# Attention kernel on one Trainium2 core: one PSUM bank moved from the plain scores to the transposed scores

## The chip, the cores and the metric

The kernel runs on one core of a Trainium2 chip. The metric is the device time of one execution in microseconds (us). TensorE appears in the rows as PE (matmuls) and PEld (weight loads), VectorE as DVE, ScalarE as ACT, GpSimd as POOL, SyncE as SP.

## What is computed

One transformer layer on 2048 tokens of width 512, cut to what matters here:

```python
xn = layernorm(x)
q, k, v = split(xn @ w_qkv.T)                  # 16 heads of 32
scores = (q @ k.T) / sqrt(32)
scores = where(causal, scores, min)
attn = softmax(scores) @ v
x = x + attn @ w_o.T + down(gelu(gate(xn)) * up(xn))
```

Projections are done as three matmuls on operands split in two (`mm3`, L47).

## The kernel before

There are three stages, one after the other: normalise and project q and k; attention; output projection and feed forward. The change is in `attention` (L312). It works through 8 pairs of heads. The names below are used throughout.

**Plain scores, or units.** For the softmax, the largest score of each query row is needed. `scores` (L808) makes a tile of plain scores, 128 queries by up to 512 keys, with one matmul (L815) into one bank of `p_s`. VectorE reduces it to a maximum: L744 for a full tile, L740 for a tile that crosses the diagonal (a custom operation and a short read of its accumulator). There are 80 units to a pair of heads, 640 in all. In the text, u1 to u8 are the units of one group.

**Turned maxima.** When a chunk of 512 query rows has all its maxima, GpSimd splits them in three (L624 to L632), and `turn_max` (L819) turns them into rows with four small matmuls (L825) into a bank of the same `p_s`. ScalarE copies them into rows of `q_stack` (L665). The next transposed scores then come out with the maximum subtracted.

**Transposed scores.** `scores_t` (L830) makes 128 keys by up to 512 queries with one matmul (L843); a tile on the diagonal gets a second small matmul that adds the mask (L852). ScalarE takes its exponential (L681) into one of 16 buffers of `e_sb`. In the text, T1 to T8 are the transposed scores of one group, and exp1 to exp8 their exponentials.

**Products.** `product_v` (L855) multiplies the exponentials with the values (L869) into `p_o`, 32 matmuls for a whole group. GpSimd adds the exponentials in pairs (L608), and `row_sums` (L875) turns the totals into row sums (L881). ScalarE copies `p_o` out (L693) at the end of a chunk.

**PSUM.** There are eight banks. `p_v` has two and `p_st3` one: the three rotate for transposed scores, and, before that, for the projected values (`values`, L57, copied out at L704 and L706). `p_s` has four, which rotate over units and turned maxima in the order of the list `ring` (L379 to L383). `p_o` has one.

**What waits for a bank.** A transposed score x waits until exponential x-3 is done (L840); the projected values v wait until values v-3 are copied (L908). A unit or a turned maximum waits until the one four places back in the ring has been reduced or copied (`bank_free`, L800).

**The order on TensorE** is written out by hand (L899 to L951). First come the value projections of the token tiles 2 to 15; behind each of the tiles 5 to 14 stand four units. Then come four rounds of two units and two transposed scores (the lead), and 80 groups k = 0 to 79. A group has its eight transposed scores (those of four steps ahead) with the units between them, then a turned maximum where one is due, the row sums of the group before (if it was not a diagonal one), the products, and the last unit. For a group whose transposed scores are off the diagonal the first part is

    T1 T2 T3 u1 u2 T4 u3 T5 u4 T6 u5 u6 T7 u7 T8

and for a diagonal one, with M for the mask matmuls,

    T1 T2 M M u1 u2 u3 T3 T4 M M u4 T5 T6 M M u5 u6 T7 T8 M M u7 turned-maximum

This first part, from T1 to the first matmul of the row sums or products, is called the score part below. Group 0 has 16 units, groups 1 to 72 have eight, and the last seven have none. Ten groups make up one pair of heads, so the pattern of a group is given by its class, k modulo 10. The scores of classes 1, 4, 8 and 9 are diagonal; each of these groups ends its score part with a turned maximum. In classes 0, 1, 3 and 6 ScalarE copies `p_o` out between exp3 and exp4.

Of the kernel before, what the change touches and what calls it, by code (L numbers as in the profile page):

```python
# [20 lines left out]
F32 = mybir.dt.float32  # L21
# [8 lines left out]
P = 128  # L30
# [7 lines left out]
W = 512  # L38
# [4 lines left out]
V_FIRST = 2  # L43
# [13 lines left out]
def values(nc, out, tt, xn_hi, xn_lo, wv_hi, wv_lo):  # L57

    t = slice(tt * P, (tt + 1) * P)
    for kt in range(KT):  # L60
        last = mm3(nc, out, xn_hi[:, kt, t], xn_lo[:, kt, t], wv_hi[:, kt, :], wv_lo[:, kt, :], kt == 0, kt == KT - 1)
    return last
# [249 lines left out]
def attention(nc, qk_scratch, v_scratch, sum_scratch, rsum_scratch, wo_t, wo_sb, attn_t, xn_hi, xn_lo, e_sb, wv_hi, wv_lo, p_v,  # L312
# [9 lines left out]
    GS = 4  # L322
    LEAD = 4
    PH = 1
    ST_BUFS = 3
    E_BUFS = 16
    S_BUFS = 4
    UNITS_GROUP = 8
    UNITS_FIRST = (20, 12)
    UNITS_AHEAD = 56  # L330
# [79 lines left out]
    with ExitStack() as ctx:  # L410
# [24 lines left out]
        recip = sb("recip", [P, W], F32)  # L435

        masked_scores = recip[:, :].bitcast(BF16).rearrange("p (b w) -> p b w", b=2)
        p_st3 = ctx.enter_context(nc.psum_tensor("p_st3", [P, W], F32))
        p_s = ctx.enter_context(nc.psum_tensor("p_s", [P, S_BUFS, W], F32))
        p_o = ctx.enter_context(nc.psum_tensor("p_o", [P, 2, HALF], F32))  # L440

# [33 lines left out]


        def bank_st(x):
            return p_v[:, x % ST_BUFS, :] if x % ST_BUFS < V_FIRST else p_st3[:, :]

        def attn_rows(p, a, qc):  # L480
            cols = slice((p // 2) * S + qc * W, (p // 2) * S + (qc + 1) * W)
# [179 lines left out]
        def _(act):  # L661
            def max_row(p, r):
                act.wait_ge(max_turned, turn_index[p, r] + 1)
                for a in range(2):
                    nc.scalar.activation(q_stack[p % PB][a][ROWS:P, r * W:(r + 1) * W],  # L665
                                         p_s[(2 + a) * D:(3 + a) * D, slot[p, r] % S_BUFS, :],
                                         ACT.Copy).then_inc(max_rows, 1)

            def exps(x):
                g, heads = piece(x)  # L670
                if g >= NSTEP:
                    return
                w = W - STEPS[g % NS][2]
                act.wait_ge(st_ready, x + 1)
                if x >= E_BUFS:
                    old = piece(x - E_BUFS)[0]
                    act.wait_ge(pv_done, old + 1)
                    act.wait_ge(pool_summed, used_up(old, (x - E_BUFS) % PIECES))
                    if STEPS[old % NS][1] == 4 * STEPS[old % NS][0]:
                        act.wait_ge(rows_done, old // GS + 1)  # L680
                nc.scalar.activation(e_sb[:, x % E_BUFS, 0:w], bank_st(x)[:, 0:w], ACT.Exp,  # L681
                                     scale=SCALE).then_inc(exp_done, 1)
# [17 lines left out]
            def value_out(v):  # L700
                act.wait_ge(v_projected, v + 1)
                if v >= 2:
                    act.wait_ge(v_stored[v % 2], 16 * (v // 2))
                nc.scalar.activation(o_sb[:, v % 2, :, :].rearrange("p b w -> p (b w)"), bank_st(v), ACT.Copy).then_inc(v_out, 1)  # L704
                for i in range(PB):
                    nc.scalar.activation(v_stack[i][:, v, :, :],  # L706
                                         bank_st(v)[:, 2 * i * D:2 * (i + 1) * D].rearrange("p (a d) -> p a d", a=2),
                                         ACT.Copy).then_inc(v_placed[i], 1)
# [19 lines left out]
        def _(dve):  # L728
# [3 lines left out]
            def unit_max(n):  # L732
# [3 lines left out]
                if b == i // 4:  # L736
                    m = MASKED_UNITS.index(n)
                    if m >= 2:
                        dve.wait_ge(maxed, MASKED_UNITS[m - 2] + 1)
                    nc.vector.tensor_tensor_reduce(out=masked_scores[:, m % 2, 0:w], in0=p_s[:, slot[n] % S_BUFS, 0:w],  # L740
                                                   in1=score_mask[:, W - w:], scale=1.0, scalar=NO_MAX, op0=ALU.add,
                                                   op1=ALU.max, accum_out=part).then_inc(maxed, 1)
                else:
                    nc.vector.reduce_max(part, p_s[:, slot[n] % S_BUFS, 0:w], AX.X).then_inc(maxed, 1)  # L744

# [53 lines left out]
        def _(pe):  # L799
            def bank_free(n):  # L800

                before = ring[n - S_BUFS] if n >= S_BUFS else None
                if before in turn_index:
                    pe.wait_ge(max_rows, 2 * turn_index[before] + 2)
                elif before is not None:
                    pe.wait_ge(maxed, before + 1)

            def scores(n):  # L808
# [3 lines left out]
                if u < 2:  # L812
                    pe.wait_ge(qk_loaded[p % PB][a], 96 * (p // PB + 1))
                bank_free(slot[n])
                nc.tensor.matmul(p_s[:, slot[n] % S_BUFS, 0:w], q_stack[p % PB][a][0:ROWS, i * P:(i + 1) * P],  # L815
                                 k_stack[p % PB][a][0:ROWS, b * W:b * W + w], start=True, stop=True
                                 ).then_inc(scored, 1)

            def turn_max(p, r):  # L819

                n = slot[p, r]
                pe.wait_ge(max_split, p * TC + r + 1)
                bank_free(n)
                for t in range(W // P):
                    last = nc.tensor.matmul(p_s[2 * D:P, n % S_BUFS, t * P:(t + 1) * P],  # L825
                                            max_cols[:, 4 * r + t, :, :].rearrange("p a d -> p (a d)"), ident[:, :],
                                            start=True, stop=True)
                last.then_inc(max_turned, 1)

            def scores_t(x):  # L830
# [6 lines left out]
                if kt == 0:  # L837
                    pe.wait_ge(max_rows, 2 * turn_index[p, qc] + a + 1)
                if x >= ST_BUFS:
                    pe.wait_ge(exp_done, x - ST_BUFS + 1)  # L840
                else:
# [61 lines left out]
            for v in range(V_FIRST, TT):  # L903
                if v == TT - 1:
                    for t in TURNS[-1]:
                        turn_max(*t)
                if v >= ST_BUFS:
                    pe.wait_ge(v_placed[1], v - ST_BUFS + 1)  # L908
                values(nc, bank_st(v), v, xn_hi, xn_lo, wv_hi, wv_lo).then_inc(v_projected, 1)
# [416 lines left out]
def layer(nc, x, x_t, wqkv_t, wo_t, gate_p, up_p, gate_up_s, down_p, down_s, out_t):  # L1326
    qk_scratch = nc.dram_tensor("qk_scratch", (2, 2, H, S), F32).ap()
    v_scratch = nc.dram_tensor("v_scratch", (S, NH, D), F32).ap()
    sum_scratch = nc.dram_tensor("sum_scratch", (NH, S), F32).ap()
    rsum_scratch = nc.dram_tensor("rsum_scratch", (NH, S), F32).ap()  # L1330
    xn_lo_scratch = nc.dram_tensor("xn_lo_scratch", (P, KT, S), F32).ap()
    with (nc.sbuf_tensor("xn_hi", [P, KT, S], F32R) as xn_hi, ExitStack() as ctx_wo):


        xn_lo_at = nc.sbuf_base
        xn_lo = ctx_wo.enter_context(nc.sbuf_tensor("xn_lo", [P, KT, S], F32R))
        acc_at = nc.sbuf_base
        acc = ctx_wo.enter_context(nc.sbuf_tensor("acc", [P, KT * S], F32))
        e_sb = nc.alloc_sbuf_tensor_at("e_sb", [P, KT * S], F32, offset=xn_lo_at)
        wv_hi = nc.alloc_sbuf_tensor_at("wv_hi", [P, KT, H], F32R, offset=acc_at)  # L1340
        wv_lo = nc.alloc_sbuf_tensor_at("wv_lo", [P, KT, H], F32R, offset=acc_at + 4 * KT * H)
        with nc.psum_tensor("p_v", [P, V_FIRST, W], F32) as p_v, nc.semaphore("v_projected") as v_projected:
            norm_and_project(nc, x, wqkv_t, qk_scratch, xn_lo_scratch, xn_hi, xn_lo, wv_hi, wv_lo, p_v, v_projected)
            wo_sb = ctx_wo.enter_context(nc.sbuf_tensor("wo_sb", [P, KT, H], F32))
            attention(nc, qk_scratch, v_scratch, sum_scratch, rsum_scratch, wo_t, wo_sb, acc, xn_hi, xn_lo, e_sb, wv_hi,
                      wv_lo, p_v, v_projected)
        project_and_feed_forward(nc, x_t, xn_lo_scratch, gate_p, up_p, gate_up_s, down_p, down_s,
                                 xn_hi, xn_lo, wo_sb, acc, out_t)
# [39 lines left out]
```

## Time and profile before

| | us |
|---|---|
| three runs, median (lowest to highest) | 1845.94 (1842.21 to 1846.26) |
| the profiled execution, its own time | 1843.35 |
| its span | 1841.5 |
| projection of q and k | 0 to about 110 |
| value projection | about 110 to 175 |
| attention groups 0 to 79 | 179.6 to 731 |
| output projection and feed forward | 735 to 1841 |

Over the span TensorE is busy 1795.3 us, VectorE 1117.0, ScalarE 702.6 and GpSimd 735.1. A matmul of 512 columns is shown with some 390 ns, but starts 0.23 us behind the one before it: the records overlap, so TensorE's busy share hides short waits, and starts are what is to be compared. In merged rows ("x6") the first number is the start of the first and the second runs to the end of the last.

### The profile page before, as it was taken

What the parts mean: (1) busy time and instruction counts of PE and PEld (TensorE: products, weight loads), DVE (VectorE), ACT (ScalarE), POOL (GpSimd) and SP (SyncE); (2) the same over time, 40 slices, a digit from 0 to 9 for tenths busy, and PEclk for the clock granted to TensorE, in tenths of its full rate; (3) what the DMA queues carried; (4) which work ended last, traced back from release to release, by engine and by line L of the source; (5) the groups of instructions that cost most, each with busy time, mean ns of one, the idle gap of its engine ahead of it and who ended that gap; (6) DMA issues with size and microseconds to landing.
All of it is one profiled execution on the core that took longest, in us unless ns stands there. A gap on an engine that the chain in (4) does not pass through costs nothing.

```text
span 1841.5 us, 28867 instructions
## 1 busy us (share of the span) xinstructions
PE 1795.3 (97%) x10496; PEld 1349.4 (73%) x10496; DVE 1117.0 (61%) x1708; ACT 702.6 (38%) x1151; POOL 735.1 (40%) x736
## 2 busy tenths in 40 slices
PE   7989999999999997999999999999999999999998
PEld 6867666566566563478888888888888888888887
DVE  5416666666666663447665675676666567566654
ACT  3313665665665664022332232333222323223222
POOL 1431778778778777012222212222222222222221
PEclk9999999999999999999999999999999999999999
DMA  8775042242242200521101101100110110110002
GB/s 279 222 214 155 9 101 59 52 101 60 52 101 61 50 17 2 216 69 35 33 2 34 34 0 34 34 23 11 34 34 0 34 34 1 34 34 0 1 1 92
DMA packets 73105, 108.59 MB, mean 59 GB/s; under 512 B 24704, under 2 KB 44784, under 8 KB 69360
## 3 DMA queue, kind: packets, MB, share of 16 engines
q1 hardware_dynamic: 73008, 107.34, 21.5%
q8 instruction: 56, 0.92, 0.2%
q14 instruction: 41, 0.34, 0.1%
HBM read 74.04 MB, written 29.59 MB: 56 GB/s over the span
## 4 chain that ended last, share of the span: by engine, by line
PE 60%; DVE 0%; issue 0%
PE p_gate L50 6%; PE p_up L50 6%; PE p_up L49 6%; PE p_gate L49 6%; PE p_up L51 6%; PE p_gate L51 6%; PE p_out L50 6%; PE p_out L49 6%; PE p_out L51 6%; PE p_out L1316 1%; PE p_gate L1316 1%; PE p_up L1316 1%; DVE acc L1246 0%
## 5 line engine op out<-in xcount | busy, mean ns | idle before, releaser
L1158 POOL TENSOR_SCALAR poly<-poly 128x1024 f32<-128x1024 f32 (+1 forms) x65 | 71.4, 1099 | 838.4 <-ACT poly L1120 838.4
L608 POOL TENSOR_TENSOR e_sum<-e_sb 128x512 f32<-128x512 f32 (+1 forms) x256 | 303.8, 1215 | 89.2 <-PE p_o L881 80.1
L744 DVE TENSOR_REDUCE max_part<-p_s 128x1 f32<-128x512 f32 x384 | 241.2, 684 | 56.1 <-PE p_s L815 54.9
L681 ACT ACTIVATE e_sb<-p_v 128x512 f32<-128x512 f32 (+3 forms) x427 | 216.6, 553 | 132.7 <-PE p_v L843 72.8
L1221 DVE SCALAR_TENSOR_TENSOR inter<-inter,gate 128x1024 f32<-128x1024 f32 (+1 forms) x65 | 78.6, 1209 | 248.2 <-ACT inter L1126 247.4
L815 PE MATMUL p_s<-k_stack,q_stack 96*128 96x512 f32 (+3 forms) x640 | 217.3, 394 | 3.1 <-DMA k_stack<-qk_scratch 2.7
L740 DVE CUSTOM_DVE_ANT_0 recip<-p_s,score_mask 128x128 bf16<-128x128 f32 (+3 forms) x256 | 119.8, 487 | 153.7 <-PE p_s L815 151.5
L1119 ACT ACTIVATE gate<-p_gate 128x1024 f32<-128x1024 f32 (+1 forms) x65 | 66.0, 1015 | 354.2 <-PE p_gate L51 354.2
L49 PE MATMUL p_gate<-xn_hi,w_hi 128*128 128x512 f32 x512 | 199.6, 390 | 0.0
L50 PE MATMUL p_gate<-xn_lo,w_hi 128*128 128x512 f32 x512 | 199.2, 389 | 0.0
L51 PE MATMUL p_gate<-xn_hi,w_lo 128*128 128x512 f32 x512 | 199.2, 389 | 0.0
L49 PE MATMUL p_up<-xn_hi,w_hi 128*128 128x512 f32 x512 | 199.2, 389 | 0.0
L50 PE MATMUL p_up<-xn_lo,w_hi 128*128 128x512 f32 x512 | 199.2, 389 | 0.0
L51 PE MATMUL p_up<-xn_hi,w_lo 128*128 128x512 f32 x512 | 199.2, 389 | 0.0
L49 PE MATMUL p_out<-i_hi,w_hi 128*128 128x512 f32 x504 | 196.1, 389 | 0.0
L50 PE MATMUL p_out<-i_lo,w_hi 128*128 128x512 f32 x504 | 196.1, 389 | 0.0
L51 PE MATMUL p_out<-i_hi,w_lo 128*128 128x512 f32 x504 | 196.1, 389 | 0.0
L1161 POOL TENSOR_TENSOR poly<-poly,gate 128x1024 f32<-128x1024 f32 (+1 forms) x65 | 178.0, 2738 | 5.4
L843 PE MATMUL p_v<-q_stack,k_stack 128*128 128x512 f32 (+3 forms) x427 | 159.5, 398 | 8.1 <-ACT e_sb L681 5.0
L815 PEld LDWEIGHTS p_s<-k_stack,q_stack 96*128 96x128 f32 x640 | 116.1, 190 | 48.6 <-issue 28.9
L869 PE MATMUL p_o<-e_sb,v_stack 128*32 128x256 f32 (+1 forms) x2304 | 147.4, 370 | 0.0
L1241 DVE TENSOR_TENSOR acc<-acc,p_out 128x2048 f32<-128x2048 f32 x63 | 143.7, 2281 | 3.3 <-PE p_out L51 3.3
(144 smaller groups left out, 3079.0 us busy)
## 6 DMA issues: line engine op xcount, KB each, us to landing
q_stack<-qk_scratch SPq DMA_DIRECT2D x48, 256.0 KB, 6.8
k_stack<-qk_scratch SPq DMA_DIRECT2D x48, 256.0 KB, 7.4
qk_scratch<-out_hi SPq DMA_DIRECT2D x32, 256.0 KB, 2.7
qk_scratch<-out_lo SPq DMA_DIRECT2D x32, 256.0 KB, 3.3
scales<-in_gate_up_s SPq DMA_DIRECT2D x128, 64.0 KB, 2.3
xn_lo_scratch<-xn_lo SPq DMA_DIRECT2D x4, 1024.0 KB, 5.2
v_scratch<-o_sb SPq DMA_DIRECT2D x16, 256.0 KB, 2.5
xn_lo<-xn_lo_scratch SPq DMA_DIRECT2D x1, 4096.0 KB, 16.9
```

The lines of the kernel that those rows point to most:

```text
L49: nc.tensor.matmul(out, w_hi, x_hi, start=first, stop=False)
L50: nc.tensor.matmul(out, w_hi, x_lo, start=False, stop=False)
L51: return nc.tensor.matmul(out, w_lo, x_hi, start=False, stop=last)
L608: nc.gpsimd.tensor_tensor(here, other, e_sb[:, (g * PIECES + a) % E_BUFS, 0:W - q0], ALU.add).then_inc(pool_summed, 1)
L681: nc.scalar.activation(e_sb[:, x % E_BUFS, 0:w], bank_st(x)[:, 0:w], ACT.Exp, scale=SCALE).then_inc(exp_done, 1)
L740: nc.vector.tensor_tensor_reduce(out=masked_scores[:, m % 2, 0:w], in0=p_s[:, slot[n] % S_BUFS, 0:w], in1=score_mask[:, W - w:], scale=1.0 ...
L744: nc.vector.reduce_max(part, p_s[:, slot[n] % S_BUFS, 0:w], AX.X).then_inc(maxed, 1)
L815: nc.tensor.matmul(p_s[:, slot[n] % S_BUFS, 0:w], q_stack[p % PB][a][0:ROWS, i * P:(i + 1) * P], k_stack[p % PB][a][0:ROWS, b * W:b * W + ...
L843: last = nc.tensor.matmul(bank_st(x)[:, 0:W - q0], k_stack[p % PB][a][:, kt * P:(kt + 1) * P], q_stack[p % PB][a][:, qc * W + q0:(qc + 1) ...
L869: last = nc.tensor.matmul(p_o[(2 * a + h) * D:(2 * a + h + 1) * D, 0, first - h * HALF:], v_stack[p % PB][:, kt, a, :], e_sb[:, (g * PIECE ...
L1161: nc.gpsimd.tensor_tensor(part_of(poly, h, parts), part_of(poly, h, parts), part_of(gate, h, parts), ALU.mult).then_inc(poly_done, 1)
L1241: nc.vector.tensor_tensor(here, here, p_out[:, :, :], ALU.add).then_inc(added, 1)
```

## The change

Transposed scores and projected values rotate over four banks instead of three; units and turned maxima over three instead of four.

```diff
@@ -322,9 +322,9 @@
     LEAD = 4
     PH = 1
-    ST_BUFS = 3
+    ST_BUFS = 4
     E_BUFS = 16
-    S_BUFS = 4
+    S_BUFS = 3
     UNITS_GROUP = 8
@@ -435,7 +435,7 @@
-        p_st3 = ctx.enter_context(nc.psum_tensor("p_st3", [P, W], F32))
+        p_st34 = ctx.enter_context(nc.psum_tensor("p_st34", [P, ST_BUFS - V_FIRST, W], F32))
         p_s = ctx.enter_context(nc.psum_tensor("p_s", [P, S_BUFS, W], F32))
@@ -475,7 +475,7 @@
         def bank_st(x):
-            return p_v[:, x % ST_BUFS, :] if x % ST_BUFS < V_FIRST else p_st3[:, :]
+            return p_v[:, x % ST_BUFS, :] if x % ST_BUFS < V_FIRST else p_st34[:, x % ST_BUFS - V_FIRST, :]
```

So transposed score x waits for exponential x-4, values v for the copies of values v-4, and a unit or turned maximum for the one three places back in the ring. The order of the instructions on every engine stays as it was.

## Rows read from the trace of the kernel before

**Rows 1.** Busy time by stretch: value projection, ten groups (one pair's worth).

```profile
core 0: us, PE busy (x) PEld busy (x) DVE busy (x) ACT busy (x) POOL busy (x), PEclk, DMA share, GB/s
110.00:175.00 65.00, 57.04 (x245) 45.44 (x243) 22.55 (x65) 15.77 (x52) 19.11 (x26) 0.95 0.66 174
...
390.40:459.34 68.94, 67.48 (x641) 42.23 (x642) 45.01 (x117) 42.99 (x92) 55.62 (x73) 1.00 0.34 70
```

**Rows 2.** Waits from 175 to 735 us: us in total, times, longest us.

```profile
PEld p_v L843 <- ACT e_sb L681: 43.5, 161, 0.8
...
PEld p_st L843 <- ACT e_sb L681: 21.8, 82, 0.7
...
PEld p_s L815 <- DVE max_part L744: 4.6, 16, 0.4
```

**Rows 3.** Timeline of PE, score part of group 32 (class 2): start us, us.

```profile
403.47 0.63 PE L843 MATMUL p_v<-q_stack,k_stack 128*128 128x512 f32 x2
...
404.62 0.43 PE L843 MATMUL p_v<-q_stack,k_stack 128*128 128x512 f32 x1
404.89 0.40 PE L815 MATMUL p_s<-k_stack,q_stack 96*128 96x512 f32 x1
...
405.87 0.64 PE L815 MATMUL p_s<-k_stack,q_stack 96*128 96x512 f32 x2
...
406.58 0.46 PE L815 MATMUL p_s<-k_stack,q_stack 96*128 96x512 f32 x1
406.88 0.40 PE L843 MATMUL p_v<-q_stack,k_stack 128*128 128x512 f32 x1
407.21 0.42 PE L881 MATMUL p_o<-e_sum,ones 128*32 128x256 f32 x4
```

**Rows 4.** Timelines of the weight loads, VectorE and ScalarE in the same group 32.

```profile
406.53 0.19 PEld L815 LDWEIGHTS p_s<-k_stack,q_stack 96*128 96x128 f32 x1 [0.24 <-DVE max_part L744]
...
404.59 3.68 DVE L744 TENSOR_REDUCE max_part<-p_s 128x1 f32<-128x512 f32 x6
...
403.90 1.08 ACT L681 ACTIVATE e_sb<-p_v 128x512 f32<-128x512 f32 x2 [1.27 <-PE p_v L843]
```

**Rows 5.** Group 33 (class 3): ScalarE's copy and exp4, then T8 and the products.

```profile
412.37 0.62 ACT L693 ACTIVATE o_sb<-p_o 128x512 f32<-128x512 f32 x1
412.85 0.63 ACT L681 ACTIVATE e_sb<-p_st 128x512 f32<-128x512 f32 x1
...
414.11 0.42 PE L843 MATMUL p_v<-q_stack,k_stack 128*128 128x512 f32 x1
414.46 0.85 PE L869 MATMUL p_o<-e_sb,v_stack 128*32 128x256 f32 x12
```

**Rows 6.** Group 39 (class 9, diagonal): last scores, turned maximum, and VectorE's maxima.

```profile
454.79 0.71 PE L815 MATMUL p_s<-k_stack,q_stack 96*128 96x512 f32 x2
...
455.90 0.41 PE L825 MATMUL p_s<-ident_bf,max_cols 128*64 128x128 bf16 x4
...
453.04 3.68 DVE L744 TENSOR_REDUCE max_part<-p_s 128x1 f32<-128x512 f32 x6
```

**Rows 7.** Group 35 (class 5): TensorE waits for GpSimd's sums; GpSimd's own start.

```profile
430.65 0.30 PE L881 MATMUL p_o<-e_sb,ones 128*32 128x128 f32 x2 [0.46 <-POOL e_sum L608]
...
422.25 4.45 POOL L608 TENSOR_TENSOR e_sum<-e_sb 128x512 f32<-128x512 f32 x4 [1.59 <-PE p_o L881]
```

**Rows 8.** Value projection, one step: four units, their maxima, the next values.

```profile
158.64 1.09 PE L815 MATMUL p_s<-k_stack,q_stack 96*128 96x512 f32 x4
...
159.07 2.48 DVE L744 TENSOR_REDUCE max_part<-p_s 128x1 f32<-128x512 f32 x4 [0.96 <-PE p_s L815]
...
159.57 0.40 PE L49 MATMUL p_v<-wv_hi,xn_hi 128*128 128x512 f32 x1
```

**Rows 9.** Value projection, early: the values that wait for ScalarE's copies.

```profile
128.33 0.50 PE L49 MATMUL p_st<-wv_hi,xn_hi 128*128 128x512 f32 x1 [0.89 <-ACT v_stack L706]
...
134.06 0.76 PE L815 MATMUL p_s<-k_stack,q_stack 96*128 96x128 f32 x3 [2.65 <-DMA k_stack<-qk_scratch]
135.54 0.80 PE L49 MATMUL p_v<-wv_hi,xn_hi 128*128 128x512 f32 x1 [0.72 <-ACT v_stack L706]
```

**Rows 10.** Busy time and granted clock (PEclk) in the stretch of group 0 at half clock.

```profile
185.50:189.00 3.50, 3.50 (x22) 1.58 (x22) 3.25 (x6) 1.20 (x2) 3.50 (x6) 0.51 0.01 2
```

## The prediction

> **What bounds the kernel now.** I read the busy times by stretch first. In ten groups of attention TensorE is shown busy for 67.48 of 68.94 us, VectorE for 45, ScalarE for 43 and GpSimd for 56 [rows 1]. No engine but TensorE is near its limit over a whole period, so the change matters only where TensorE waits for a bank, and these waits are short. The list of waits says for what: its weight loads waited 243 times, 65.3 us in all, for an exponential (a bank of transposed scores), but only 16 times, 4.6 us, for a maximum (a bank of plain scores) [rows 2]. By this list the change takes a bank from a place with little waiting to one with much. But the 65.3 us are not recoverable time: the load of a matmul can lie under the matmul before it, and what counts is the start of the next matmul. And the 4.6 us say nothing of how close the other 624 units came to waiting. So I went through one score part of each class by its timelines, in starts.
>
> **The margin of the units.** Group 32 (class 2, all units 512 wide), in us from T1 at 403.47. VectorE starts its first maximum at 1.12 and the six take 3.68, so one takes 0.69 and they follow each other at (3.68 - 0.69) / 5 = 0.60; max1 to max4 end at 1.81, 2.41, 3.01 and 3.61 [rows 4]. With four banks u7 waits for max3: its load starts at 3.06, 0.05 behind it [rows 4], and its matmul at 3.11; T8 comes at 3.41, the row sums at 3.74 [rows 3]. With three banks u4 waits for max1, u5 for max2, u6 for max3 and u7 for max4. Where a load has waited, the next matmul comes 0.34 behind the load's start (406.53, then 406.88 [rows 3, 4]) instead of 0.23. The new chain:
> - T4 and T5 wait for nothing; u4 loads at 1.86, u5 at 2.46, u6 at 3.06; u7 at 3.66 (its natural place behind T7 is 3.63).
> - T8 at 3.66 + 0.34 = 4.00, the row sums 0.33 later at 4.33. That is **0.59 us later** than now.
> VectorE is not delayed: while u4's bank is reused it still has two tiles queued. Its pace of 0.60 sets TensorE's. The fourth bank of transposed scores gives nothing here, since u7 and not an exponential is in front of T8.
>
> **The gain of the transposed scores.** Group 33 (class 3) is the other extreme: its units are 128, 256 and 384 wide, VectorE is quick with them, and ScalarE copies `p_o` out between exp3 and exp4 [rows 5]. From T1 at 410.49, exp4 runs from 2.36 to 2.99, and exponentials follow at 0.48 (two take 1.08, one 0.60 [rows 4]). T7 waits for exp4 now, and T8 follows at 3.62, products at 3.97 [rows 5]. With four banks T8 waits for exp4, at 3.04, and the products follow 0.43 behind: 3.47, **0.50 us earlier**.
>
> **The other classes**, by the same two rules (a bank is free 0.05 behind the end of its maximum or exponential, the next matmul 0.34 behind a load that waited), each with its own widths. Class 0 +0.29: u7 is bound by max4 at 3.67. Class 6 +0.38. Class 7 +0.25 and class 5 +0.41: two units of 256 or 384 bring VectorE forward. In the diagonal classes three units stand together and transposed scores are narrower. Four banks end the wait of T6 for exp3, now 0.25 us, but the turned maximum at the end then waits for max5 instead of max4. In group 39, from T1 at 451.96, max5 ends at 1.08 + 4 x 0.60 + 0.69 = 4.17, and the turned maximum, now at 3.94, could not start before 4.3 [rows 6] (it takes some 0.1 more than a unit to follow): +0.37. In the others of this kind: class 1 +0.03, class 4 -0.21, class 8 -0.07.
>
> Twice GpSimd is in the way. In class 5, from the second pair on, TensorE waits for GpSimd's sums already: 0.46 us of idle in group 35 (0.72 us against the same group of the first pair, where nothing is normalised) [rows 7]. GpSimd's chain started from a row sum two groups back, so it doesn't move with this score part, and +0.41 disappears in it: 0 there. In class 9 TensorE waits some 0.13 for GpSimd, so +0.24 is left of 0.37.
>
> **Sum over the groups with units** (1 to 72; eight of classes 1 and 2, seven of the others; of class 5 only the first pair's counts): 7 x 0.29 + 8 x 0.03 + 8 x 0.59 - 7 x 0.50 - 7 x 0.21 + 0.41 + 7 x 0.38 + 7 x 0.25 - 7 x 0.07 + 7 x 0.24 = 2.0 + 0.2 + 4.7 - 3.5 - 1.5 + 0.4 + 2.7 + 1.8 - 0.5 + 1.7 = **+8.0 us**.
>
> **The rest.** Groups 73 to 78 have no units and only gain: 0.50 for each off the diagonal (73, 76, 77), 0.3 for 74; 75 and 78 wait for GpSimd. That is **-1.8**. In the lead T4 to T8 come one exponential sooner (-0.4); group 0, whose 14 units already run at VectorE's pace, gives back 0.6 at its end: **+0.2**. In the value projection four units stand in a row. Now the fourth follows at 0.23; the next values come at 159.57. With three banks it waits for the first maximum, at 159.07 + 0.69 = 159.76: its load starts at 159.81 and the values at 160.15, 0.58 later [rows 8]. There are nine such steps (one of the ten has a wait for a load in it); four have a narrow first unit, another clock or a queue in front of VectorE, with 0.25 to 0.75. The last is followed by the turned maxima, which cost about the same. Together **+5.3**. The fourth bank helps at two places there: values that waited for ScalarE's copies, 0.89 and 0.72 us idle [rows 9]. The first gain is eaten by the load of `k_stack` at 134.06, which doesn't depend on it; the second is 135.54 against about 134.65: **-0.9**.
>
> Sum: 8.0 - 1.8 + 0.2 + 5.3 - 0.9 = **+10.8 us**. Nothing behind attention is touched: TensorE fills the rest by itself. The profiled execution took 1843.35, which gives 1854.2; its median is 1845.94, 2.6 higher, which gives 1856.7. The four times lie around 1844.4, so I say **1855**.
>
> **Bounds.** For a wait of a unit, no row shows it three places back. The cheapest value is that only the load is late and the next matmul follows as now (0.23 behind): 0.1 less for each group whose u7 waits and for each value step, together some 4 us less. The dearest is that each of the four waiting units of a group adds its own 0.11: for the 36 groups off the diagonal with wide units up to 0.2 each, 7 more. In the unit groups the gain in class 3 could be nothing if u5 to u7 wait too: 3.5 more. So +6 to +19; I take the chain, whose every step has a row.
>
> **A rule on the pages.** The Trainium skill, "Perfetto Trace Analysis", section Matmuls, lets independent matmuls rotate through the banks so that their emptying overlaps. It doesn't say how to split them; by the rows, the bank belongs where the time of emptying (0.60 against 0.48) is longer.
>
> **Rivals.**
> 1. *The exponentials decide.* If VectorE were ahead of the units by more than I read, only the gains would be left: T8 no longer held by exp4 or exp5, which is 0.50 in classes 3 and 6, about 0.3 in class 0, the 0.1 to 0.2 of classes 2, 5 and 7, and 0.25 in each diagonal class. 7 x (0.5 + 0.5 + 0.3 + 0.5 + 1.0) = 20 us, less what GpSimd holds back, and the 5.3 of the value projection goes too: about 1830. It decides from the point where a maximum takes under (3.06 - 1.12) / 4 = 0.49 instead of 0.60. For it stand 65.3 against 4.6 us of waits [rows 2]; against it the 0.60 between maxima and that max4 ends 0.5 behind u7's present start [rows 4]. 5 in 100.
> 2. *A wash.* TensorE's losses in class 2 and gains in class 3 balance, as group lengths shift where GpSimd waits (it is busy 56 of 69 us [rows 1]) and where value steps are covered by ScalarE's waits for its stores. Then within 3.7 us of 1845.9. 17 in 100.
> 3. *The clock falls.* Group 0, where units go at VectorE's pace, is where the granted clock was at half (0.51, 1.2 GHz) for 3.5 us [rows 10]. The other groups have 1.00 [rows 1]. If a longer score part brought the same into one group of every ten, half of 3.4 us each is lost: 8 x 1.7 = 14 more, 1869. [...] 5 in 100. The Trainium skill, "TensorE: Matmul & The Clock Gate", section "A second HAM failure mode: psum-queue depth-cycling", tells of this pattern, a clock that goes up and down as short waits for banks recur; no row here shows it outside group 0.
>
> **Numbers.** Forecast 73 in 100, with its own range of 1849 to 1862. Rival 1 and 3 of the 17 of rival 2 make up "faster" (8), 13 of rival 2 and 4 of the forecast's lower end "same" (17), the rest "slower" (75). About 0.2% (3.7 us) is what can be told from no change. Faster than that 0.08, within it 0.17, slower 0.75. The range for 8 in 10: 1845 to 1863.
>
> **What would show it.** TensorE's waits for a maximum should grow from 16 to about 200 and those for an exponential fall below 100. Group 32's row sums should come at 4.3 from its T1, group 33's products at 3.5, and ten groups should take about 70 us instead of 68.94. Value steps should be 0.6 longer. If ten groups take under 68.9, the chain of maxima is wrong; if the clock's row falls below 1.00 inside attention, rival 3 is right.

## The result, and the profile after

The changed kernel takes 1852.33 us in the median of five runs (1850.55 to 1853.22), against 1843.66 us for the kernel before (1842.21 to 1846.26, now also five runs). The ratio is 1.0046 with a 95% interval of 1.0035 to 1.0058: slower by 8.7 us. The forecast was 1855 with 1845 to 1863 around it, from a sum of +10.8.

The waits of TensorE's weight loads in the kernel after, from 175 to 742 us (us in total, times, longest us), answer to [rows 2]. The row of L825 is a wait of the matmul itself, for a turned maximum:

```profile
PEld p_s L815 <- DVE max_part L744: 47.2, 148, 0.7
...
PEld p_st L843 <- ACT e_sb L681: 7.7, 18, 0.8
...
PE p_s L825 <- DVE max_part L744: 7.0, 29, 0.4
...
PEld p_v L843 <- ACT e_sb L681: 4.9, 14, 0.4
PEld p_s L815 <- DVE max_part L740: 4.5, 22, 0.3
```

Weight-load waits for an exponential went from 243 (65.3 us) to 32 (12.6 us); those for a maximum from 16 (4.6 us) to 170 (51.7 us). By these waits alone the change would have saved 5.6 us, and with the waits at the matmuls themselves (7.3 us before, 11.2 after) still 1.7. It cost 8.7, so the list of waits is no balance. My reading is that two waits of the same length are not worth the same, since one can lie partly under a running matmul; no run here takes this apart, but the lightened kernels below give a size: there 51 us less of the loads' waits for exponentials, with 9 more for maxima, made the groups 22.4 us shorter.

Where the time went is read from stretches cut at the same instruction in both traces. Groups 1 to 72, those with eight units, take 495.54 us before and 504.37 after. The row of that stretch, the kernel before and then the kernel after (us, then busy us and count of PE, PEld, DVE, ACT and POOL, granted clock, DMA share, GB/s):

```profile
190.66:686.20 495.54, 485.72 (x4611) 304.02 (x4610) 324.98 (x841) 309.74 (x663) 391.34 (x509) 1.00 0.29 62
```

```profile
190.10:694.47 504.37, 491.94 (x4611) 306.66 (x4610) 323.27 (x841) 310.70 (x663) 392.48 (x510) 1.00 0.28 61
```

That is +8.8. The clock is 1.00 in both. The other stretches between the same instructions: up to T1 of the lead +0.4 (175.39 and 175.82), lead and group 0 -1.0 (15.27 and 14.28), groups 73 to the first matmul of the output projection -1.9 (49.49 and 47.61), and the rest of the span +0.9. Together +7.2, the difference of the two spans (1841.5 and 1848.7). The rest of the span is 1105.8 to 1107.3 us in all traces, whatever the split, so its 0.9 is not put down to the change.

Group 32 in the kernel after, timeline of TensorE's matmuls; T1 is at 406.68, and the rows answer to [rows 3]:

```profile
406.68 0.63 PE L843 MATMUL p_v<-q_stack,k_stack 128*128 128x512 f32 x2
...
408.56 0.50 PE L815 MATMUL p_s<-k_stack,q_stack 96*128 96x512 f32 x1
408.90 0.39 PE L843 MATMUL p_v<-q_stack,k_stack 128*128 128x512 f32 x1
409.16 1.09 PE L815 MATMUL p_s<-k_stack,q_stack 96*128 96x512 f32 x2
410.09 0.39 PE L843 MATMUL p_st<-q_stack,k_stack 128*128 128x512 f32 x1
410.35 0.50 PE L815 MATMUL p_s<-k_stack,q_stack 96*128 96x512 f32 x1
410.69 0.40 PE L843 MATMUL p_st<-q_stack,k_stack 128*128 128x512 f32 x1
411.02 0.42 PE L881 MATMUL p_o<-e_sum,ones 128*32 128x256 f32 x4
```

The weight loads of u4, u5, u6 and u7 in the same stretch, each with a wait for VectorE, and VectorE's six maxima, which answer to [rows 4]:

```profile
408.56 0.19 PEld L815 LDWEIGHTS p_s<-k_stack,q_stack 96*128 96x128 f32 x1 [0.28 <-DVE max_part L744]
...
409.15 0.19 PEld L815 LDWEIGHTS p_s<-k_stack,q_stack 96*128 96x128 f32 x1 [0.30 <-DVE max_part L744]
409.75 0.19 PEld L815 LDWEIGHTS p_s<-k_stack,q_stack 96*128 96x128 f32 x1 [0.41 <-DVE max_part L744]
...
410.35 0.19 PEld L815 LDWEIGHTS p_s<-k_stack,q_stack 96*128 96x128 f32 x1 [0.30 <-DVE max_part L744]
```

```profile
407.81 3.68 DVE L744 TENSOR_REDUCE max_part<-p_s 128x1 f32<-128x512 f32 x6
```

VectorE's row is the same as before (3.68 for six), and TensorE's loads now come at its pace: 408.56, 409.15, 409.75, 410.35, each 0.60 behind the last. The row sums come 4.34 behind T1 instead of 3.74. Group 33 is the opposite case, [rows 5]: T1 is at 414.31, and the products come at 3.47 instead of 3.97. The rows, TensorE and then ScalarE:

```profile
417.35 0.50 PE L843 MATMUL p_st<-q_stack,k_stack 128*128 128x512 f32 x1
417.78 0.42 PE L869 MATMUL p_o<-e_sb,v_stack 128*32 128x256 f32 x4
```

```profile
416.67 0.63 ACT L681 ACTIVATE e_sb<-p_st 128x512 f32<-128x512 f32 x1
```

T8's matmul starts 0.05 behind the end of exp4 (416.67 + 0.63 = 417.30), as forecast for it.

### The profile page after: what moved, and what is told of

Its sections match the earlier page's. It is cut to its first block, busy times and chain, and to the rows that moved or that the text cites. A ratio compares the mean times of both kernels' runs of the same rounds, so it can differ in the third digit from the quotient of the medians.

```text
span 1848.7 us, 28867 instructions
## 1 busy us (share of the span) xinstructions
PE 1798.8 (97%) x10496; PEld 1348.7 (73%) x10496; DVE 1117.7 (60%) x1708; ACT 702.9 (38%) x1151; POOL 736.7 (40%) x736
## 4 chain that ended last, share of the span: by engine, by line
PE 60%; DVE 0%; issue 0%
PE p_gate L50 6%; PE p_up L50 6%; PE p_gate L49 6%; PE p_up L49 6%; PE p_gate L51 6%; PE p_up L51 6%; PE p_out L50 6%; PE p_out L49 6%; PE p_out L51 6%; PE p_out L1316 1%; PE p_gate L1316 1%; PE p_up L1316 1%; DVE acc L1246 0%
## 5 line engine op out<-in xcount | busy, mean ns | idle before, releaser
L815 PE MATMUL p_s<-k_stack,q_stack 96*128 96x512 f32 (+3 forms) x640 | 242.7, 419 | 10.1 <-DVE max_part L744 5.5
L681 ACT ACTIVATE e_sb<-p_v 128x512 f32<-128x512 f32 (+1 forms) x320 | 162.5, 570 | 180.2 <-PE p_v L843 108.9
L681 ACT ACTIVATE e_sb<-p_st 128x512 f32<-128x512 f32 (+2 forms) x320 | 154.1, 523 | 16.5 <-PE p_st L843 7.3
```

## The experiments

The theory: gains and losses are two separate things that add. A unit is held when VectorE's pace of 0.60 us reaches the bank that is `S_BUFS` places back; a transposed score is held when ScalarE's pace of 0.48 reaches the one `ST_BUFS` places back. All ratios below are against the kernel before, with their 95% intervals; "groups 1 to 72" is the stretch shown above, cut at the same instructions.

**The loss alone: three banks and three.** The kernel before with `S_BUFS = 3`; one bank lies idle.

```diff
-    S_BUFS = 4
+    S_BUFS = 3
```

> Three banks for transposed scores, three for units, one bank unused: the loss alone. My theory (units are held by VectorE's pace of 0.60 us, and gains and losses add): the score parts of classes 0, 5, 6, 7 and 2 are as long as with the change (4.27, 4.08, 4.34, 3.95, 4.34), class 3 is back at 3.96, the turned maximum of classes 1 and 9 stays bound by max5 (4.61 and 4.63), classes 4 and 8 rise to 4.45 and 4.5. Sum over the groups about +16, the value projection +5.3, the tail nothing: 1843.7 + 22 = about 1866. Rival (the two rotations are coupled, so that a fourth bank of transposed scores brings nothing while units are held): about as the changed kernel, 1852.

Measured: 1865.21 us, ratio 1.0120 (1.0097 to 1.0144), against some 1866 expected. Groups 1 to 72 take 511.21, which is +15.7 against before (+16 expected). The score parts by class are, in the medians of the trace, 4.27, 4.62, 4.34, 3.96, 4.47, 4.09, 4.33, 3.95, 4.47 and 4.63 for classes 0 to 9. The row of its stretch:

```profile
core 0: us, PE busy (x) PEld busy (x) DVE busy (x) ACT busy (x) POOL busy (x), PEclk, DMA share, GB/s
196.87:708.08 511.21, 500.49 (x4610) 307.71 (x4609) 325.50 (x841) 313.37 (x663) 390.45 (x508) 1.00 0.28 60
```

So one bank fewer for the units costs 15.7 us in the groups, and the fourth bank of transposed scores gives 511.21 - 504.37 = 6.8 of it back. The rival, that the fourth bank brings nothing while units are held, falls. In seven of the ten classes it is right in detail, though: the score parts of classes 0, 1, 2, 5, 6, 7 and 9 are the same with three or four banks of transposed scores, to 0.02. The 6.8 us come from classes 3, 4 and 8 (0.49, 0.35 and 0.15 a group).

**Is it VectorE's pace?** The work of VectorE is made lighter under both splits. These two kernels leave out every second column of a full tile when they take its maximum, and scale the exponentials down so that nothing overflows, so they do not compute the layer.

```diff
-                                     scale=SCALE).then_inc(exp_done, 1)
+                                     scale=0.1 * SCALE).then_inc(exp_done, 1)
...
-                    nc.vector.reduce_max(part, p_s[:, slot[n] % S_BUFS, 0:w], AX.X).then_inc(maxed, 1)
+                    nc.vector.reduce_max(part, p_s[:, slot[n] % S_BUFS, 0:w:2], AX.X).then_inc(maxed, 1)
```

> The kernel before with VectorE's work lightened: the maximum of a unit off the diagonal is taken over every second column (256 of 512), and the exponentials' scale is a tenth of the true one so that nothing overflows; the rest is as it was. My theory: units were hardly held before, so only group 0 and some 0.06 us a group are won: about 1838 to 1842.

> The changed kernel with the same lightening (maximum over every second column of the units off the diagonal, a tenth of the exponentials' scale). My theory: at a pace near 0.35 us VectorE no longer holds a unit in three banks, so only the gains of the fourth bank of transposed scores are left: 10 to 20 us below the lightened kernel before, 1820 to 1830. Rival (three banks cost by something else than VectorE's pace, such as the wait itself or its place on TensorE's queue): the lightened changed kernel is no faster than the lightened kernel before.

Measured: 1839.60 us with the banks of before (ratio 0.9980, 0.9969 to 0.9990), 1817.28 us with those of after (0.9869, 0.9848 to 0.9890), 3 us below the range expected. With a lighter maximum the changed split is 22 us faster than the old one, where it was 8.7 slower. Groups 1 to 72 tell it without the noise of the rest:

```profile
186.81:681.87 495.06, 484.53 (x4611) 305.61 (x4610) 246.83 (x841) 309.63 (x663) 394.65 (x512) 1.00 0.29 62
```

```profile
188.17:660.82 472.65, 464.36 (x4610) 310.99 (x4609) 241.31 (x841) 307.25 (x663) 394.40 (x511) 1.00 0.30 65
```

The first is the lightened kernel before: VectorE is busy for 78 us less than in the kernel before, and the groups are 0.5 us shorter. There VectorE cost next to nothing. The second is the lightened changed kernel, and it is 22.4 us shorter than the first. The same exchange of banks is a loss with the full maximum and a gain with the short one, which shows the mechanism of the forecast.

The price of the first rival (20 us) was about right in total, but not in its parts. The diagonal groups, counted there with 7 us, became 13 us shorter. Classes 2, 5 and 7 together, counted with 3.5 us of gain, lost 1.1, since class 2 became 3.0 us longer (half of its groups by 0.4 to 1.1 each). Four times VectorE stood still there for a transfer for which it does not wait in the lightened kernel before, and units behind it waited with it (us in total, times, longest us):

```profile
DVE rcompact L757 <- DMA compact<-sum_scratch: 4.8, 4, 1.5
```

So the gain of 22.4 us is what is left after a limit that the faster kernel met for the first time.

**The order of the matmuls.** If the chain of maxima is what holds u7, starting it sooner should help.

```diff
-                        for part in {2: (0, 1), 3: (2,), 4: (3,), 5: (4, 5), 6: (6,)}.get(n, ()):
+                        for part in {0: (0,), 1: (1,), 2: (2,), 3: (3,), 4: (4,), 5: (5,), 6: (6,)}.get(n, ()):
```

> The changed kernel, and in the 43 score parts off the diagonal the units stand one behind each transposed score (T1 u1 T2 u2 ... T7 u7 T8) instead of T1 T2 T3 u1 u2 T4 .... My theory: VectorE's chain of maxima starts 0.47 earlier, so u7's bank is free at 3.20 instead of 3.66: score parts of 3.87 in classes 2 and 6, 3.83 in class 0, about 3.5 in class 7, class 3 unchanged at 3.47; sum about -13 against the changed kernel, so about 1838 to 1840, faster than both. Rival (the order does not matter because VectorE's total work in a group sets the length): 1852.

Measured: 1844.70 us, ratio 1.0011 (1.0000 to 1.0023): faster than the change, but no faster than the kernel before, though faster than both had been expected. Groups 1 to 72 take 496.12, 8.2 less than with the change, where some 13 were expected. The score part of class 2 is 4.09 instead of 3.87, that of class 6 is 4.22 instead of 3.87. VectorE in group 32, whose T1 is at 402.71:

```profile
402.91 0.56 DVE L740 CUSTOM_DVE_ANT_0 recip<-p_s,score_mask 128x384 bf16<-128x384 f32 x1 [1.74 <-PE p_s L815]
403.39 0.08 DVE L740 DVE_READ_ACCUMULATOR2_ANT max_part<- 128x1 f32 x1
403.39 0.35 DVE L757 RECIPROCAL rcompact<-compact 128x32 f32<-128x32 f32 x1
403.66 3.61 DVE L744 TENSOR_REDUCE max_part<-p_s 128x1 f32<-128x512 f32 x6
```

The first row is u8 of the group before, issued behind the products and 0.28 ahead of T1. VectorE is at it, and at a reciprocal, until 0.95 behind T1, so issuing u1 0.47 sooner brought the chain forward by 0.18 only. VectorE's idle 1.74 in front of it lies in the product phase, in which no unit is issued.

**u8 sooner, with both splits.** The alternating order, u8 of the groups off the diagonal behind T8 instead of behind the products, and u1 of the diagonal groups between T1 and T2.

```diff
                         scores_t(x + n)
+                        if n == 0:
+                            some_units(0, 8)
                         scores_t(x + n + 1)
...
+                early = not DIAG[(GS * k + LEAD) % NS]
+                if early:
+                    some_units(7, 8)
                 for t in TURNS[k]:
...
-                some_units(7, 8)
+                if not early:
+                    some_units(7, 8)
```

> The changed kernel (four and three banks) with the alternating order, with u8 of the groups off the diagonal issued right behind T8 instead of behind the products, and with u1 of the diagonal groups between T1 and T2. In the alternating run class 2 took 4.09 and class 6 took 4.22 where 3.87 was expected, since VectorE was still at the u8 of the group before (its u1 began at 0.95 and 1.02 instead of 0.66). My theory: with u8 early VectorE is free at T1 behind every group off the diagonal, so class 6 comes at 3.87 + 0.23, class 7 at 3.5 + 0.23 (each with u8 in it, and 0.23 less at the end of the group), and classes 1, 8 and 4 end 0.25, 0.25 and 0.15 sooner; classes 2 and 9 follow a diagonal group and gain nothing: some 8 us less than the alternating run, about 1836. Rival (it is not the late u8 but VectorE's total that holds the units): as the alternating run, 1844.

> The same order with the banks of the kernel before (three and four). My theory: now the exponentials are in front in the classes with ScalarE's copy (0, 3, 6 stay at 3.97 to 4.01 less the early u8), T6 still waits for exp3 in the diagonal ones, and only classes 2 and 7 gain some 0.15 each: about 1840, so with this order the changed split of the banks is the better one by some 4 us, the other way round than with the order of before.

Measured: with four and three banks 1838.65 us, ratio 0.9972 (0.9961 to 0.9983); with three and four 1844.18 us, 1.0002 (0.9993 to 1.0011). In this order the changed split is the better one, as expected, and faster than the kernel before. Groups 1 to 72 take 489.56 and 497.70. Two expectations missed. The first kernel was expected 2.6 us lower: behind the products the second large matmul follows the first by 0.34 instead of 0.23. That gap lay between u8 and T1 and now lies between T1 and u1, so that the chain of maxima starts 0.11 later. Why that gap is wider behind the products, no run shows. The second was expected to gain and did not: in the diagonal groups u1 pushes T2 and the masks back by 0.34, exp1 starts that much later, and with three banks T6 still waits for exp3; classes 1, 4 and 8 have score parts of 4.94, 4.65 and 4.70 (4.61, 4.31 and 4.42 before).

**The value projection.** Two of the four units move into the middle of the next values.

```diff
+        if between and kt == 1:
+            between()
...
+                split = v - 1 in BEHIND_V and v < TT - 1
+                values(nc, bank_st(v), v, xn_hi, xn_lo, wv_hi, wv_lo, two_more if split else None).then_inc(v_projected, 1)
                 for i in range(BEHIND_V.get(v, 0)):
+                    if i < 2 or v == TT - 2:
```

> The changed kernel; in the value projection two of the four units stand in the middle of the next values' twelve matmuls and two behind the values, so that never more than two stand in a row. My theory: the fourth unit no longer waits for the first maximum, the steps are as short as before (from the fifth unit to the 41st 33.4 us instead of 38.7), and 4 to 5 us of the change's cost are gone: about 1847.5. Rival (the value projection is held by the stores of the values, so the units' waits are covered): no difference, 1852.

Measured: 1850.05 us, ratio 1.0031 (1.0020 to 1.0043), 2.5 us above what was expected, and an interval that overlaps that of the change. From the fifth unit to the 41st it is 34.1 us (38.67 with the change, 33.39 before), so the steps are mended as expected. But group 0 took 12.65 us instead of 10.57 in this trace, with the clock at half for 6.8 us from 182.5 on, so this single trace gives nearly half of the 4.6 us back. Added to the reordered kernel:

> The reordered changed kernel with the units of the value projection split two and two as well. My theory: the two gains lie in stages that follow each other, so the value steps are back at 34.1 us from the fifth unit to the 41st, and the sum is 2 to 4 us below the reordered kernel's 1838.65: 1835 to 1837. Rival (what the value projection wins is given back in group 0, whose units go at VectorE's pace and which took 12.65 instead of 10.57 in the split run's trace): no difference, 1838.5.

Measured: 1833.61 us, ratio 0.9958 (0.9944 to 0.9971), against 0.9972 (0.9961 to 0.9983) without it; the intervals overlap slightly, at a difference of some 2.5 us by the ratios. It came out 1.4 us below the expected range. From the fifth unit to the 41st it takes 34.2 us, and group 0 has its half clock here too (11.54 us). This is the fastest version that computes the layer: 7.5 us below the kernel before on the same chip.

**The fourth bank in the value projection.**

```diff
+        def bank_v(v):
+            return p_v[:, v % 3, :] if v % 3 < V_FIRST else p_st34[:, 0, :]
...
-                if v >= ST_BUFS:
-                    pe.wait_ge(v_placed[1], v - ST_BUFS + 1)
-                values(nc, bank_st(v), v, xn_hi, xn_lo, wv_hi, wv_lo).then_inc(v_projected, 1)
+                if v >= 3:
+                    pe.wait_ge(v_placed[1], v - 2)
+                values(nc, bank_v(v), v, xn_hi, xn_lo, wv_hi, wv_lo).then_inc(v_projected, 1)
```

> The changed kernel with the projected values alone rotating over three banks as before (transposed scores still over four). My theory: TensorE waits again for ScalarE's copies at the eighth group of values or so, twice, 0.9 and 0.7; the first lies under the load of k_stack, so +0.9 against the changed kernel, 1852 to 1854, and the fifth unit comes near 140 instead of 136 only if the clock is at half there too. Rival (the four banks themselves brought the 4.9 us by which the fifth unit came sooner in the trace after): +4 to +5, 1857.

Measured: 1853.93 us, ratio 1.0064 (1.0048 to 1.0079). Its interval overlaps that of the change, so a verdict by time is not to be had. In its trace the wait is back (TensorE, behind the load of `k_stack`):

```profile
134.61 1.01 PE L818 MATMUL p_s<-k_stack,q_stack 96*128 96x128 f32 x3 [2.19 <-DMA k_stack<-qk_scratch]
136.09 0.79 PE L49 MATMUL p_v<-wv_hi,xn_hi 128*128 128x512 f32 x1 [0.47 <-ACT v_stack L709]
```

and the fifth unit comes at 141.36, against 135.98 in the trace after; 1.8 us of that is a load of `k_stack` that came later (134.61 and 132.78). The granted clock from 134.3 to 141.2 us, in this kernel and then in the kernel after:

```profile
134.30:141.20 6.90, 6.12 (x15) 4.76 (x16) 1.07 (x6) 2.38 (x9) 0.06 (x1) 0.51 0.30 118
```

```profile
134.30:141.20 6.90, 6.20 (x28) 4.66 (x26) 3.14 (x11) 3.04 (x12) 1.08 (x5) 1.00 0.39 152
```

At 0.51 (1.2 GHz) TensorE did 15 matmuls, at 1.00 (2.4 GHz) 28, some of them narrower; the value matmuls follow each other at 0.43 us in the one and at 0.23 in the other. In both it had stood still for 2 us before, for `k_stack`. The kernel before has the same half clock there:

```profile
134.30:141.20 6.90, 6.18 (x17) 4.74 (x17) 0.99 (x6) 2.52 (x10) 0.00 (x0) 0.51 0.30 115
```

Over the traces of this study, the two-and-five one aside, the fifth unit comes at 137.9 to 141.4 in the five kernels with three banks for values, and at 135.9 to 139.0 in the six with four. Part of this is where the stage begins, which the banks don't touch: its first value matmul stands at 108.4 to 111.6. Counted from that matmul the ranges lie apart: 29.4 to 30.5 us to the fifth unit with three banks, 26.7 to 28.5 with four, 2.5 less in the mean. The half clock that began within this stretch lasted 6.8 us (once 10.2) with three banks, and 3.4 (once 6.8) with four, some 3.5 less in the mean. So the fourth bank is worth about 2.5 us there: an estimate of 0.9 for the wait it removes, and of 1.6 for the half clock (3.5 us at 0.43 instead of 0.23 a matmul). Why the clock was at half for less time stays open.

**The opposite split: two and five.**

```diff
-    ST_BUFS = 3
+    ST_BUFS = 2
-    S_BUFS = 4
+    S_BUFS = 5
```

> The opposite split: two banks for transposed scores and values, five for units. My theory: each transposed score waits for the exponential two before it, which breaks ScalarE's chain (0.54 to 0.58 a score instead of 0.48), so the score parts off the diagonal take 4.2 (4.6 with ScalarE's copy) and the fifth bank of units gives nothing: 30 us or more above before, 1873 to 1890.

Measured: 1930.17 us, ratio 1.0473 (1.0457 to 1.0489), 87 us above before where 30 to 47 were expected. The sign is right, the size is not. The waits from 190 to 820 us in it:

```profile
PEld p_v L842 <- ACT e_sb L680: 151.7, 351, 0.9
POOL e_sum L607 <- PE p_o L880: 145.0, 40, 8.5
...
PE p_v L842 <- ACT e_sb L680: 44.9, 121, 0.6
```

I read this as the chain of TensorE and ScalarE without slack, in which each pair of transposed scores waits for the pair before it. I had costed the groups off the diagonal only, at 4.2 us (4.6 with ScalarE's copy); they took 4.6 (4.9), 0.9 more than before in all six classes. The diagonal ones took 1.1 to 1.4 more, which fits a score, its mask matmul and its exponential that now follow one another. And six times inside attention the granted clock was at half for 3.4 us (from 197.8, 221.7, 279.7, 358.2, 767.8 and 791.7 us), where the trace before has it once; by half of their length these explain no more than some 10 of the 87 us. How the 87 us divide among these causes was not tested further.

## Why the prediction was right

Its steps against the medians of the trace after, score part by class:

| class | forecast, us | measured, us |
|---|---|---|
| 0 | +0.29 | +0.27 |
| 1 | +0.03 | 0.00 |
| 2 | +0.59 | +0.61 |
| 3 | -0.50 | -0.49 |
| 4 | -0.21 | -0.19 |
| 5 (first pair; 0 in the others) | +0.41 | +0.46 (+0.01 by the group's length) |
| 6 | +0.38 | +0.38 |
| 7 | +0.25 | +0.28 |
| 8 | -0.07 | -0.10 |
| 9 (0.24 net of a wait for GpSimd) | +0.37 | +0.36 |

- *The margin of the units* held in each link: loads 0.60 apart, the next matmul 0.34 behind a load that waited, VectorE not delayed. The sum over the groups was +8.0 and is +8.8.
- *Class 9 was wrong.* I took 0.13 us of its 0.37 as covered by a wait for GpSimd that no row showed: I had inferred it from a difference between two groups. In the trace after, the group is longer by the whole 0.36 (7.38 and 7.74), seven times: 7 x 0.12 is the 0.8 us by which the sum was short.
- *Class 5 was right*: its score part grew by 0.4, its length not at all (7.65 us in both traces for group 35), since GpSimd's sums ended it before and still do [rows 7].
- *The groups without units* gave -1.9, forecast -1.8, with some luck: group 74 became 0.76 us shorter instead of 0.3, and group 75 gave 0.32 of it back. The other three gave 0.49 each, as forecast.
- *The value projection* was half right. From the fifth unit to the 41st it was to lose 5.3 and lost 5.3 (33.39 and 38.67). TensorE and VectorE in the step of the 21st to 24th unit, in the kernel after, answer to [rows 8]:

```profile
156.86 0.86 PE L815 MATMUL p_s<-k_stack,q_stack 96*128 96x512 f32 x3
158.04 0.50 PE L815 MATMUL p_s<-k_stack,q_stack 96*128 96x512 f32 x1 [0.32 <-DVE max_part L744]
158.38 0.40 PE L49 MATMUL p_v<-wv_hi,xn_hi 128*128 128x512 f32 x1
```

```profile
157.29 2.48 DVE L744 TENSOR_REDUCE max_part<-p_s 128x1 f32<-128x512 f32 x4 [1.55 <-PE p_s L815]
```

  The first maximum ends at 157.29 + 0.69 = 157.98, the load follows at 158.04 and the values at 158.38, 0.34 on. But the start of the stage, forecast at -0.9, was -4.9 in this pair of traces (140.83 and 135.98). The stage itself began 1.1 sooner (110.33 and 109.27), which the change doesn't touch, and the load of `k_stack` came 1.3 sooner. The half clock of 6.8 us behind that wait [rows 9] was gone, while one of 3.4 us, from 118.6 on, stands in the trace after and not in the one before:

```profile
118.60:122.00 3.40, 3.40 (x10) 2.62 (x9) 0.00 (x0) 0.00 (x0) 3.29 (x3) 0.50 1.05 222
```

  This is the term that was mis-sized. By the experiments it is about -2.5 instead of -0.9; the forecast had only the wait in it, and no clock. It is the largest known part of what the sum of 10.8 has above the 8.7 measured; the rest is within what single traces differ by.
- *Lead and group 0*: forecast +0.2, measured -1.0. The lead gave -0.5 (forecast -0.4). Group 0 was to lose 0.6 and gained 0.5 (11.05 and 10.57), but the trace before has 3.4 us of half clock in it [rows 10] and the trace after has none, so this pair of traces doesn't show that term.
- *The rivals.* Exponentials did not decide; the lightened kernels show that they would have in most classes, had VectorE been lighter. It was no wash either: 8.7 us is more than the 3.7 set for it. The clock stayed at 1.00 in groups 1 to 72, so rival 3 did not come. The rule that stood beside it (the Trainium skill, "TensorE: Matmul & The Clock Gate", section "A second HAM failure mode: psum-queue depth-cycling", a clock that goes up and down as short waits for banks recur) is borne out by no row of this change; the two-and-five kernel, with its six stretches at half clock, shows something like it, but no run ties them to its waits.

## What to carry to other kernels

Judge a buffer by its consumer's pace and by what stands behind the waiting instruction, not by the list of waits: here 65 us of waits against 5 pointed at the wrong queue. A faster consumer can also meet a limit that was hidden before, as VectorE met the transfer in the lightened kernel. Where two rotations share a fixed number of banks, compute for each the moment at which the bank of n places back is free, for both values of n, and look at the last member of the burst; the split and the order of issue are one question, since the split that lost 0.46% with one order won 0.28% with another (0.42% with the value projection mended too). To find out who holds whom, make the suspect's work lighter under both versions.

## What was not expected of the hardware

The lightened maximum (every second column, 256 of 512) took 0.42 us on average instead of 0.68. The row from 250 to 600 us in the lightened changed kernel:

```profile
L744 DVE TENSOR_REDUCE max_part<-p_s 128x1 f32<-128x256 f32 x253 | 96.4, 419 | 45.3 <-PE p_s L815 42.1
```

After TensorE's wait for `k_stack` (2.0 to 3.8 us), the granted clock was at half for 6.8 us in some traces, for 3.4 in others and not at all in three, with nearly the same instructions there. The longest wait, 3.78 us, was followed by 3.4 us at half clock, and one of 2.65 by 6.8. Traces of this kernel differ by some 1.6 or 3.2 us for this alone (an estimate from 0.43 us a matmul instead of 0.23), and a term of that size can't be read from one pair of them.
